# A decoder layer's passes in another order, with cross-attention's mask added by VectorE instead of TensorE

### What is the reference?

```python
# self-attention, 16 heads of 16 (x: 32 x 112 x 256)
attn = softmax(q @ k.T / sqrt(16)); out = attn @ v; x = x + out
# cross-attention, 4 heads of 64 (mem_seq: 32 x 375 x 256)
xn, mn = rmsnorm(layernorm(x)), rmsnorm(mem_seq)
q, k, v = rope(xn @ q_w) / 8, rope(mn @ k_w), mn @ v_w
probs = softmax(where(mem_mask, q @ k.T, -2.38e38))
x = x + (probs @ v) @ out_w
# experts: router, one of 8 experts for each token
...
```

### What was edited?

`cross_max` of TensorE no longer issues the matmuls of `ones` with `mask_add`; VectorE replaces its two `tensor_reduce` of 112 x 750 by four `tensor_tensor_reduce` of 112 x 375, which add `mask_add`, negate and take the minimum, and write the sum to a new tile `masked`. The mask is now loaded to all 128 partitions instead of two. The stages stand in another order in the lists of TensorE, ScalarE, VectorE and GpSimd, and self-attention's half 1 comes ahead of half 0 from the diagonal on.

```diff
@@ -161,6 +161,7 @@
         mask_add = carve(P, [S + KT], BF16)
         first_row = carve(P, [2], BF16)
         nm = carve(T, [H])
+        masked = carve(T, [2 * GP, S + 1], BF16)
         nmx = carve(T, [G])
         ctxn = carve(KP, [KT, D])
         xn2 = carve(T, [D])
@@ -313,9 +314,8 @@
                 sp.wait_ge(Z["pe_kv"], b)
                 sp.dma_start(ctxT, a["ctxT"][b]).then_inc(Z["ld_ctxT"], 16)
                 sp.wait_ge(Z["act_mask"], b)
-                sp.wait_ge(Z["ones_ready"], 1)
                 plain(sp)
-                sp.dma_start(mask_rows[0:GD + 1:GD, :], a["mask"][b].to_broadcast([2, S])).then_inc(Z["ld_mask"], 16)
+                sp.dma_start(mask_rows, a["mask"][b].to_broadcast([P, S])).then_inc(Z["ld_mask"], 16)
 
             def context_rows(b):
                 sp.wait_ge(Z["act_sq"], KT * b)
@@ -496,16 +496,12 @@
             def cross_max(b, u, S_on):
                 pe.wait_ge(Z["act_qT"], b + 1)
                 pe.wait_ge(Z["act_kxT"], b + 1)
-                pe.wait_ge(Z["act_mask"], b + 1)
-                if S_on:
-                    pe.wait_ge(Z["act_sexp"], KC * (b + 1) + 2 - u)
+                if S_on:
+                    pe.wait_ge(Z["act_sexp"], KC * (b + 1) + 1 + u)
                 for n in range(2):
                     rows = slice(GD * n, GD * n + GD)
-                    pe.matmul(U[u][0:T, n, 0:S], top(qxT[rows, u * T:(u + 1) * T]), top(kxT[rows, 0:S]),
-                              start=True, stop=False)
-                for n in range(2):
-                    rows = slice(GD * n, GD * n + GD)
-                    mm = pe.matmul(U[u][0:T, n, 0:S], ones[rows, 0:T], mask_add[rows, 0:S], start=False, stop=True)
+                    mm = pe.matmul(U[u][0:T, n, 0:S], top(qxT[rows, u * T:(u + 1) * T]), top(kxT[rows, 0:S]),
+                                   start=True, stop=True)
                 mm.then_inc(Z["pe_xmax"], 1)
 
             def self_scores(b):
@@ -519,7 +515,7 @@
 
             def self_shift(b, c):
 
-                pe.wait_ge(Z["pool_D"], KC * b + c + 1)
+                pe.wait_ge(Z["pool_D"], KC * (b + 1) - c)
                 for n in range(2):
                     mm = pe.matmul(V[c][0:T, n, 0:HQ * T], ones[0:T, 0:T],
                                    neg_diag[:, HC * c + HQ * n:HC * c + HQ * n + HQ, :], start=False, stop=True)
@@ -559,13 +555,13 @@
                 pe.wait_ge(Z["act_v"], b + 1)
                 if not isinstance(b, int) or b > 1:
                     pe.wait_ge(Z["dve_x2"], b - 1)
-                pe.wait_ge(Z["act_sexp"], KC * b + c + 1)
+                pe.wait_ge(Z["act_sexp"], KC * (b + 1) - c)
                 for o in range(KC):
                     for q in range(HQ):
                         h = HC * o + HQ * c + q
                         mm = pe.matmul(pvT_ps[HV * q:HV * q + HV, h // HQ, :], v1[:, h, :],
                                        prob[:, HC * c + HQ * (q // HT) + HT * o + q % HT, :], start=True, stop=True)
-                if c == KC - 1:
+                if c == 0:
                     mm.then_inc(Z["pe_pv"], 1)
 
             def pv_turn(b):
@@ -624,16 +620,16 @@
             pe.wait_ge(Z["ones_ready"], 1)
             def iteration(i, N_on=True, S_on=True, C_on=True, L_on=True, R_on=True, Q_on=True):
                 N, S, C, L, R, Q = i + 2, i + 1, i, i - 1, i - 2, i - 3
+                if C_on:
+                    self_pv(C, 1)
+                if C_on:
+                    self_pv(C, 0)
                 if L_on:
                     cross_max(L, 1, C_on)
-                if C_on:
-                    self_pv(C, 0)
-                if C_on:
-                    self_pv(C, 1)
+                if S_on:
+                    qk(S)
                 if Q_on:
                     router_count(Q)
-                if S_on:
-                    qk(S)
                 if C_on:
                     pv_turn(C)
                 if L_on:
@@ -643,17 +639,17 @@
                 if L_on:
                     cross_exp_last(L)
                 if S_on:
+                    v(S)
+                if S_on:
                     self_max(S, 0)
-                if C_on:
-                    x2_turn(C)
                 if S_on:
                     self_max(S, 1)
                 if L_on:
                     cross_pv(L, C_on)
+                if C_on:
+                    x2_turn(C)
                 if S_on:
                     self_scores(S)
-                if S_on:
-                    self_shift(S, 0)
                 if C_on:
                     q_proj(C)
                 if L_on:
@@ -664,12 +660,12 @@
                     self_shift(S, 1)
                 if L_on:
                     out_proj(L)
-                if C_on:
-                    q_turn(C)
                 if R_on:
                     x3_turn(R, C_on)
-                if S_on:
-                    v(S)
+                if C_on:
+                    q_turn(C)
+                if S_on:
+                    self_shift(S, 0)
                 if R_on:
                     router_logits(R)
                 if N_on:
@@ -825,7 +821,7 @@
                 copy(qxT[:, :], qxT_ps).then_inc(Z["act_qT"], 1)
 
             def self_exp(b, c):
-                act.wait_ge(Z["pe_sexp"], KC * b + c + 1)
+                act.wait_ge(Z["pe_sexp"], KC * (b + 1) - c)
                 act.wait_ge(Z["pe_pv"], b)
                 act.activation(prob[:, HC * c:HC * c + HC, :].rearrange("p (a h) t -> p a (h t)", a=2),
                                V[c][0:T, :, 0:4 * T], ACT.Exp, scale=HD ** -0.5).then_inc(Z["act_sexp"], 1)
@@ -857,7 +853,7 @@
 
             def mask_op(b):
                 act.wait_ge(Z["ld_mask"], 16 * (b + 1))
-                act.wait_ge(Z["pe_xmax"], 2 * b)
+                act.wait_ge(Z["dve_xmax"], 2 * b)
                 act.wait_ge(Z["pe_kT"], b)
                 act.activation(mask_add[:, 0:S], mask_rows[:, :], ACT.Copy, bias=-BIG, scale=BIG)\
                    .then_inc(Z["act_mask"], 1)
@@ -877,19 +873,17 @@
                 if L_on:
                     cross_exp(L, (0, 1))
                 if C_on:
-                    mask_op(C)
+                    ctx_k_copy(C)
                 if L_on:
                     cross_exp(L, (2,))
                 if S_on:
-                    squares(S)
+                    v_copy(S)
                 if C_on:
                     x2_copy(C)
                 if C_on:
-                    ctx_k_copy(C)
-                if C_on:
                     ctx_v_copy(C)
-                if S_on:
-                    self_exp(S, 0)
+                if C_on:
+                    mask_op(C)
                 if L_on:
                     enc_copy(L)
                 if C_on:
@@ -901,9 +895,11 @@
                 if C_on:
                     q_copy(C)
                 if S_on:
-                    v_copy(S)
+                    self_exp(S, 0)
                 if N_on:
                     x_copy(N)
+                if S_on:
+                    squares(S)
 
             act.wait_ge(Z["ones_ready"], 1)
             x_copy(0)
@@ -1043,11 +1039,14 @@
 
             def cross_max(b):
                 dve.wait_ge(Z["pool_Dx"], b)
+                dve.wait_ge(Z["act_mask"], b + 1)
                 for u in range(2):
                     dve.wait_ge(Z["pe_xmax"], 2 * b + u + 1)
-                    dve.tensor_reduce(nmx.rearrange("p (n u) -> p u n", n=2)[:, u, :], U[u][0:T, :, 0:S],
-                                      AX.X, ALU.max, negate=True)\
-                       .then_inc(Z["dve_xmax"], 1)
+                    plain(dve)
+                    for n in range(2):
+                        k = dve.tensor_tensor_reduce(masked[:, 2 * u + n, 0:S], U[u][0:T, n, 0:S], mask_add[0:T, 0:S], -1.0, 4.0 * BIG,
+                                                     ALU.add, ALU.min, nmx[:, 2 * n + u:2 * n + u + 1])
+                    k.then_inc(Z["dve_xmax"], 1)
 
             def self_out(b):
 
@@ -1131,26 +1130,26 @@
                     cross_max(L)
                 if Q_on:
                     gate_place(Q)
+                if S_on:
+                    q_expand(S, 0)
                 if C_on:
                     self_out(C)
+                if S_on:
+                    q_expand(S, 1)
                 if C_on:
                     stats2(C)
-                if S_on:
-                    q_expand(S, 0)
-                if S_on:
-                    q_expand(S, 1)
-                if C_on:
-                    apply2(C)
                 if N_on:
                     stats1(N)
                 if S_on:
                     self_max(S, 0)
+                if C_on:
+                    apply2(C)
                 if S_on:
                     self_max(S, 1)
+                if C_on:
+                    k_rope(C)
                 if L_on:
                     cross_enc(L)
-                if C_on:
-                    k_rope(C)
                 if C_on:
                     q_rope(C)
                 if N_on:
@@ -1185,8 +1184,7 @@
```

(45 more changed lines are left out.)

### What did one profiled run look like?

One profiled execution on the slowest core, in us unless ns is written; L12 is line 12 of the kernel. 1 busy time (PEld: TensorE's weight loads), 2 busy tenths in 40 slices (PEclk: granted clock), 3 DMA queues, 4 the chain that ended last, 5 costly groups with the idle time before them and its releaser, 6 DMA issues.

```text
span 900.0 us, 25971 instructions
## 1 busy us (share of the span) xinstructions
PE 841.2 (93%) x7669; PEld 718.6 (80%) x7670; DVE 519.1 (58%) x1596; ACT 457.5 (51%) x1317; POOL 358.4 (40%) x495
## 2 busy tenths in 40 slices
PE   3799999999999999999999999974999999999993
PEld 2578888888888888888888888754899999999993
DVE  2567778877777877787787778633222222222221
ACT  1355665665566556556655655511454455445551
POOL 1323443453454445435444543312243334444331
PEclk9799999999999999999999999965999999999997
DMA  5222343343334333322222226142112111111110
GB/s 152 87 72 79 92 117 83 90 96 95 83 91 110 91 88 92 102 60 67 71 60 59 60 69 185 39 150 69 43 54 56 49 50 49 52 51 50 52 49 10
DMA packets 37916, 69.15 MB, mean 77 GB/s; under 512 B 11442, under 2 KB 23201, under 8 KB 37506
## 3 DMA queue, kind: packets, MB, share of 16 engines
q1 hardware_dynamic: 31826, 55.93, 23.1%
q0 software_dynamic: 6064, 12.89, 4.7%
HBM read 57.25 MB, written 12.46 MB: 77 GB/s over the span
## 4 chain that ended last, share of the span: by engine, by line
PE 90%; DVE 2%; issue 1%; ACT 1%; DMA 1%; POOL 0%; ACTq 0%; SPq 0%; DVEq 0%; POOLq 0%
PE pair L726 14%; PE bank L736 13%; PE bank L584 9%; PE bank L411 7%; PE bank L455 6%; PE pair L535 5%; PE bank L420 4%; PE pair L517 3%; PE pair L524 3%; PE bank L597 3%; PE bank L468 3%; PE bank L566 3%; PE pair L539 3%; PE bank L462 3%; PE pair L486 2%; PE pair L504 2%
## 5 line engine op out<-in xcount | busy, mean ns | idle before, releaser
L769 ACT ACTIVATE arena<-bank 128x224 f32<-128x224 f32 (+2 forms) x323 | 122.7, 391 | 146.4 <-PE bank L455 47.7
L726 PEld LDWEIGHTS pair<-arena 128*128 128x128 f32 x1120 | 132.0, 194 | 4.5 <-ACT arena L769 2.8
L726 PE MATMUL pair<-arena 128*128 128x128 f32 x1120 | 132.5, 277 | 2.3 <-ACT arena L769 2.3
L736 PE MATMUL bank<-mem,arena 128*128 x560 | 126.8, 379 | 1.5 <-ACT arena L948 1.5
L736 PEld LDWEIGHTS bank<-mem,arena 128*128 128x128 f32 x560 | 103.7, 190 | 14.6 <-issue 1.9
L1325 POOL TENSOR_SCALAR arena<-arena 112x1 f32<-112x1 f32 x96 | 39.3, 410 | 186.9 <-DVE arena L977 184.3
L948 ACT ACTIVATE arena<-pair,arena 128x128 f32<-128x128 f32 x280 | 76.2, 383 | 59.6 <-PE bank L736 57.9
L411 PE MATMUL bank<-ident,arena 112*128 112x112 f32 (+2 forms) x546 | 86.4, 272 | 15.0 <-DVE arena L981 11.1
L843 ACT ACTIVATE probx<-pair,arena 125x448 f32<-125x448 f32 x96 | 57.4, 632 | 74.1 <-PE pair L539 74.1
L1264 DVE COPY arena<-mem 128x1024 f32 x35 | 24.3, 694 | 116.4 <-PE pair L726 115.4
L411 PEld LDWEIGHTS bank<-ident,arena 112*128 112x128 f32 (+2 forms) x546 | 64.5, 144 | 26.4 <-issue 17.1
(11 more groups left out here) (141 smaller groups left out, 1481.3 us busy)
## 6 DMA issues: line engine op xcount, KB each, us to landing
arena<-in_ctx SPq DMA_DIRECT2D x32, 375.0 KB
ctxT<-in_ctxT SPq DMA_DIRECT2D x32, 375.0 KB, 3.0
mem<-in_w SPq DMA_DIRECT2D x20, 512.0 KB, 7.9
mem<-in_w SPq DMA_DIRECT2D x2, 3072.0 KB, 13.8
mem<-in_x SPq DMA_DIRECT2D x32, 112.0 KB, 7.1
x_rows<-arena SPq DMA_DIRECT2D x32, 112.0 KB, 1.9
x_rows<-mem SPq DMA_DIRECT2D x32, 112.0 KB, 2.0
arena<-in_b SPq DMA_DIRECT2D x1, 1024.0 KB, 4.9
```

What stands on the lines that cost most here:

```text
L726: mm = pe.matmul(hT_ps[odd][:, k, :], w1_now[:, c, P * k:P * k + P], xsT[:, c, :], start=(c == 0), stop=(c == KC - 1))
L736: mm = pe.matmul(y_ps, hidT[:, k, :], w2[:, e, FC + k, :], start=(k == 0), stop=(k == FC - 1))
L769: return act.activation(dst, src, ACT.Copy)
```

### How long did it take before?

| | before |
|---|---|
| median of three | 898.22 us |
| profiled execution: time, span | 901.73 us, 900.0 us |
| TensorE busy | 841.2 us, 93% |
| VectorE busy | 519.1 us, 58% |
| ScalarE busy | 457.5 us, 51% |
| GpSimd busy | 358.4 us, 40% |
| mean granted TensorE clock | 0.968 of full |
| VectorE busy, 300 to 400 us | 78.56 us |

### What happened to the run time?

New time over old: 1.0149, so slower.

The change makes the kernel slower: 911.62 us (median of 4, 909.67 to 913.38) against 898.3 us before, a ratio of 1.0149 with a 95% interval from 1.0129 to 1.0169. Predicted were 891.8 us, between 886.5 and 902 us.

A forecast was written before the change was run, and what follows sets the result against it. TensorE was taken to bound the 32 passes: 0.32 us of removed matmuls less 0.12 us of waits gains 0.2 us a pass, 6.4 us in all, from 898.2 to about 891.8 us, range 886.5 to 902 us.

The forecast's parts named there:

- TensorE bounds the passes, and only what it executes counts, unless the new order makes it wait: In the 32 passes over batch rows, whatever TensorE no longer executes shortens a pass, barring waits from the new order.
- The pass of 18.3 us: In the kernel before, one pass over a batch row was taken as a gapless 18.3 us chain of TensorE instructions.
- The mask's matmuls give 0.32 us a pass, 10.3 us in all: Removing four ones-with-mask matmuls at each pass's chain end saves 0.32 us, 10.3 us over 32 passes, if nothing waits.
- The other matmuls are the same, only in another order: On TensorE, the matmuls other than the mask's stay the same and are only reordered; no cost was added for them.
- 0.2 us less: Net gain forecast for each of 32 passes, with 0.12 us of waits in all; 6.4 us for the kernel.
- Four reductions take 2.1 us, and the scores behind them wait 0 to 0.2 us: VectorE's four 375-column score reads take about 2.1 us; cross-attention's exact scores on TensorE wait 0 to 0.2, say 0.1 us.
- 3.99 us: TensorE's work in the new order from the router logits to cross-attention's exact scores, against 4.0 us needed by VectorE.
- The way to slower that I named, 0.7 us each and 911 us: Reductions at 0.7 us each make TensorE wait 0.7 us a pass: about 911 us; any slowdown over 0.2% had chance 0.21.
- The later stages, by the same durations, keep a few tenths of slack each: Stages after cross-attention's exact scores keep a few tenths of a microsecond of slack each, the exponentials almost none.

### Why was the prediction wrong?

The kernel became 13 us slower instead of 6 us faster. The main cause is a collision that the new order makes: GpSimd's two `affine_select` for self-attention's diagonals now run at the same time as VectorE's rope of the keys. The rope's last operation, a tensor_tensor of 125 x 384 with both inputs in SBUF, takes 1.23 us instead of 0.56 us, the selects 1.30 instead of 0.98 us each. (A select is the instruction that puts eight heads' negated maxima on their diagonals.) Behind the rope VectorE normalizes cross-attention's output, and TensorE stands 0.29 us for it in each pass and then runs the five matmuls behind it in 0.75 instead of 0.52 us. With the selects cut to one head of eight and VectorE's work unchanged, that operation took 0.56 us again, the pass fell from 17.67 to 17.15 us, TensorE's chain closed, and the kernel fell from 903.4 to 885.6 us. The second cause is the new place of ScalarE's squares, which delays loads and the start: with the squares alone put back the kernel fell from 911.6 to 903.4 us.

Point by point:

- TensorE bounds the passes, and only what it executes counts, unless the new order makes it wait: right, and the condition was the outcome. In the stretch from 300 to 400 us it is busy 97.66 us instead of 99.80 us. The pass of 18.3 us that I named for the kernel before was misread: its passes take 17.57 us.
- The mask's matmuls give 0.32 us a pass, 10.3 us in all: this term was too large. In the new order with and without them the kernel takes 914.1 and 911.6 us, 2.5 us (the runs of the two overlap), and a late pass 17.84 and 17.67 us. The two pieces of 0.16 us did leave TensorE's chain, but self-attention's products, next in line, then began about 0.1 us late and took 0.97 instead of 0.90 us; why isn't shown. In the old order the mask's part alone took 899.7 us against 897.8 us: there another chain, over VectorE's norm, took the gain.
- The other matmuls are the same, only in another order, so they cost the same: wrong both ways. The second call of cross-attention's scores for the maxima takes 0.31 instead of 0.17 us, now that self-attention's products stand ahead of it. The 16 matmuls of self-attention's maxima take 0.37 us in one piece instead of 0.35 and 0.41 us in two. With the squares put back and small selects, a pass took 17.15 us, 0.42 us less than before, where I had forecast 0.2 us less; the kernel's 885.6 us then lie below my range too.
- Four reductions take 2.1 us, and the scores behind them wait 0 to 0.2 us: right. They took 1.96 us (0.55 us each, started every 0.47 us, with an accumulator read of 0.08 us hidden behind), and no wait showed. A part of that is luck: TensorE's own work from the logits to the exact scores, which I had put at 3.99 us, took 4.45 us (300.24 to 304.69 us) and left VectorE more time. The way to slower that I named, 0.7 us each and 911 us, hit the time and not the cause.
- "The later stages, by the same durations, keep a few tenths of slack each": this is the step that failed. It carried over the rope's 0.56 us, and measured were 1.23 us. The durations were not the same, because two engines that had worked one after the other now worked at once. Before, the selects ended at 304.5 us and the rope's last operation began at 305.6 us. The new order has GpSimd begin with half 1, whose maximum VectorE still takes last and now behind a part of the norm, so that both selects follow both maxima: they start 2.6 us after cross-attention's products do (312.2 and 309.6 us), where before it was 0.8 us (302.55 and 301.7 us). And the rope, which had stood behind cross-attention's output, now stands directly behind the maxima. VectorE's order alone did no harm: with small selects in the same order TensorE didn't wait.
- I followed the compute engines' lists and not the queue's. The squares, moved to the end of ScalarE's pass, release the context rows' load, and the tokens' load stands behind that one in the same queue. It now goes out so late that its 5.8 us to the landing stand in the chain, and passes took up to 18.4 us. The squares also hold GpSimd's setup of the router behind them once, which made the third pass start at 67.9 instead of 64.7 us. With the squares back in mid-pass it started at 64.4 us and the kernel took 903.4 us, 8.2 us less.

So the steps are 911.6 - 8.2 (squares) - 17.8 (selects) = 885.6 us, and both losses lie in the order, none in the mask. Together they are 26.0 us, about twice the 13.3 us by which the kernel became slower: the new order and the mask's part gain the other 12.7 us. Of the 17.8 us, 13.9 us are measured in 27 passes of the loop and are the collision's. In the profiled executions 3.6 us more lie in the start, where the clocks of the two differed.

The Trainium skill, page "SBUF — State Buffer", section "Who interferes with whom", says that a VectorE instruction with two SBUF inputs contends with a GpSimd instruction that reads SBUF, that the port pair they share is an exclusive lock, and that the order of issue decides who blocks. The traces agree in part. The first select ran from 312.2 to 313.5 us, and the rope's last operation, started at 312.7 us, ended at 313.95 us, 0.4 us behind the select's end, where alone it takes 0.56 us. But two rope operations of 96 columns that started inside that same select (312.26 and 312.43 us) kept their 0.25 us, so not each overlap is a block. Behind them the normalization of cross-attention's output, with one input in PSUM, ran beside the second select and kept its 0.43 us.

What stays open: whether GpSimd's halves, v's product or the norm put back alone would have the selects end ahead of the rope wasn't tried, and the kernel before wasn't run with small selects. The kernel of 885.6 us leaves out seven of eight heads' shifts, so it shows what the collision costs and is no replacement.

### What carries over to other kernels?

When stages are reordered, lay the new timelines of all engines over each other before using old durations: a VectorE operation with two SBUF inputs and a GpSimd select that reads SBUF are priced by whether they overlap, and here the first took 2.2 times as long. Then follow each moved instruction to what it releases, a buffer and so a load in an in-order queue, and to everything behind that load. If a pass has no idle TensorE left, a gain from fewer matmuls arrives only if every ring over the other engines is shorter than the new pass.

### What did the hardware show that I had not expected?

- `tensor_tensor` with SBUF inputs beside GpSimd's `affine_select`: 1.23 us instead of 0.56 us at 384 columns, and, in the run with the rope behind cross-attention's output, up to 1.03 us instead of 0.25 us at 96 columns; two others of 96 columns, started inside the first select of the kernel after, kept 0.25 us. The select took 1.30 us instead of 0.98 us.
- `tensor_tensor_reduce` of 112 x 375 from PSUM with a bf16 SBUF operand takes 0.55 us and is issued as two instructions, the second (0.08 us) hidden.
- Two bf16 matmuls of 64 rows and 375 columns take 0.31 us of the chain behind fp32 matmuls of another shape, and 0.16 to 0.17 us behind another such pair. Whether the type or the shape makes the difference, no run here separates. The 16 matmuls of self-attention's maxima took 0.37 us in one piece, against 0.35 and 0.41 us in two halves of eight.
- The same four matmuls of the query projection take 0.87 us of the chain behind the bf16 shift and 1.05 us straight behind the fp32 scores.
